# A two-layer decoder on eight cores: each core finishes only its own 128 tokens, the expert is chosen behind the down products, and loads, waits and order are cut finer

### What is the reference?

```python
x = x + attn0(layernorm(x))      # windowed causal attention, 16 heads of 8, rope, window 32
x = x + xattn0(layernorm(x), ctx)  # cross attention to 77 context tokens
x = x + ffn0(layernorm(x))       # 128 -> 512 -> 128, exact gelu
x = x + attn1(layernorm(x))      # linear causal attention, silu, rope, gate, layernorm
x = x + xattn1(layernorm(x), ctx)  # cross attention with padding mask
x = x + ffn1(layernorm(x))

def ffn1(x, ...):
    base = einsum('btd,de->bte', x, W_base) + b_base
    h = relu(einsum('btd,ndh->nbth', x, W_enc) + b_enc[:, None, None, :])       # 8 x 32
    recon = einsum('nbth,nhd->nbtd', h, W_dec) + b_dec[:, None, None, :]
    losses = mean((recon - x[None]) ** 2, axis=(2, 3))                          # over all 512 tokens
    top1 = argmin(losses, axis=0)
    adp = connected_idx[top1]
    mid = relu(einsum('btd,bdr->btr', x, W_down[adp]) + b_down[adp][:, None, :])  # 128 -> 64
    return base + einsum('btr,brd->btd', mid, W_up[adp]) + b_up[adp][:, None, :]
```

### Which lines change?

Every core finishes only the 128 tokens of its own quarter of the row. A selector `mine` (a 128x128 identity in the place of the own quarter, zeros elsewhere) picks their normalised rows, transposed, in `own_rows`, and adds their residual in `own_base`. The down products of all eight experts (4 matmuls of 128x128) are made before the choice; after it, ScalarE and VectorE scale two 128x128 blocks of `mid` each by 0 or 1, and TensorE sums all eight up products and the bias in one bank. One store of 64 KB takes the place of two of 128 KB, and the bias of the base goes into the last addition.

The identity is made by GpSimd. The input x comes laid out by partition; its first half and the four projection weights (256 KB) are loaded ahead of the second half, and the rest of pack a comes in two pieces (344 KB, 349 KB). The part of pack b for the second layer comes after pack c. Cross queries, maxima, gelu, ffn and transposes are split into single steps with their own waits, and the order on all engines is another; the two small weight products (`wo_mix`, `wg`) join the set-up of the cross attentions. The matmuls on zeros go from 103 to 81: up to the first projection from 15 to 20, after the last cross output from 21 to 3, and between them from 67 to 58.

```diff
 MASKED = -1e30
-WARM_START = 10
...
-PACK_A = dict(ident=P, wq=P, wq_sw=P, wk=P, wk_sw=P, wv=KVH * HD, head_mean=P, cos=S, sin=S,
+PACK_A = dict(wq=P, wk=P, wq_sw=P, wk_sw=P, wv=KVH * HD, head_mean=P, cos0=T, sin0=T, cos1=T, sin1=T,
               mix_d0=P, mix_d1=P, mix=2, wo=P, gain=1, in_group=REP, of_group=NG)
-PACK_B = dict(wq0=NG * P, wk0=NG * SPLIT, wv0=P, wo0=P, wq1=NG * P, wk1=NG * SPLIT, wv1=P, wo1=P, head_of=GH,
-              bq0=NG, bq1=NG, bk1=NG, bv1=P, same_head=NR * WIN, less=1)
+PACK_B = dict(wq0=NG * P, wk0=NG * SPLIT, wv0=P, wo0=P, wo1=P, head_of=GH, bq0=NG, bv1=P, same_head=NR * WIN, less=1,
+              wq1=NG * P, wk1=NG * SPLIT, wv1=P, bq1=NG, bk1=NG)
 PACK_C = dict(w1=FF, b1=NF, w2=NF * P)
 PACK_D = dict(wq=P, wq_sw=P, wk=P, wk_sw=P, wv=P, ln_w=1, ln_b=1, wo=P, causal=CH, head_block=P)
-PACK_E = dict(w_base=P, w_enc=NE * EH, w_down=NE * ER, b_dec=NE, w_dec=2 * P, w_decT=2 * P, same_expert=P,
-              of_expert=NE // 2, number=NE, falling=NE)
+PACK_E = dict(w_base=P, w_enc=NE * EH, w_down=NE * ER, w_up=NE * ER, b_down=NU, b_dec=NE, w_dec=2 * P, w_decT=2 * P, same_expert=P,
+              of_expert=NE // 2, number=NU + 1, falling=NE)
...
-        w_up = sb("w_up", [ER + 1, P, NE])
-        w_up_t = win_exp[1][0:ER + 1, 0:2, :].rearrange("p g k -> p (g k)").rearrange("p (e n) -> p e n", n=NE)
-        w_up_s = sb("w_up_s", [ER + 1, P])
-        mid = sbs("mid", [ER + 1, T])
+        chosen = sb("chosen", [P, NU + 1])
+        route_t = sb("route_t", [P, NU + 1, NE])
+        own_xT = sb("own_xT", [P, P])
+        mid = sb("mid", [P, NU, P])
+        own_out = sb("own_out", [P, P])
...
+                span = slice(where[first][0], where[last][1])
+                sp.dma_start(packs[key][0][:, span], d[f"pack_{key}"][:, span]).then_inc(signal, 16)
+
+            sp.dma_start(X[0][:, :, :], d["x"][:, 0, :, :]).then_inc(x_in[0], 16)
+            part_of("a", "wq", "wk_sw", pack_in["a"])
+            sp.dma_start(X[1][:, :, :], d["x"][:, 1, :, :]).then_inc(x_in[1], 16)
+            part_of("a", "wv", "sin0", half_tables_in)
+            part_of("a", "cos1", "of_group", tables_in)
             sp.dma_start(packs["m"][0][:, :], d["pack_m"]).then_inc(pack_in["m"], 16)
             sp.dma_start(ctxT[:, :], d["ctxT"]).then_inc(ctx_in, 16)
-            sp.dma_start(packs["b"][0][:, :], d["pack_b"]).then_inc(pack_in["b"], 16)
+            part_of("b", "wq0", "less", pack_in["b"])
             sp.dma_start(wg1T[:, :], d["wg1T"]).then_inc(small_in, 16)
             sp.dma_start(wg2[:, :], d["wg2"]).then_inc(small_in, 16)
             sp.dma_start(mask_u8[:, :], d["mask"]).then_inc(small_in, 16)
             sp.dma_start(conn_i[:, :], d["conn"].partition_broadcast(P)).then_inc(small_in, 16)
-            sp.dma_start(b_downT[:, :], d["b_downT"]).then_inc(small_in, 16)
+            sp.dma_start(b_up[:, :], d["b_up"]).then_inc(small_in, 16)
             sp.dma_start(b_enc[:, :], d["b_enc"]).then_inc(small_in, 16)
             sp.dma_start(rows[:, :, :], d["rows"].partition_broadcast(P)).then_inc(rows_in, 16)
             for key in ("c", "d", "e"):
                 sp.dma_start(packs[key][0][:, :], d[f"pack_{key}"]).then_inc(pack_in[key], 16)
-            sp.dma_start(w_up[:, :, :], d["w_up"]).then_inc(w_up_in, 16)
-            for b in HALVES:
-                sp.wait_ge(x_new[b], 6)
-                sp.dma_start(out[T * b:T * (b + 1)].rearrange("(c p) e -> p c e", p=P), X[b][:, :, :]).then_inc(stored, 16)
-            sp.wait_ge(stored, 16 * NB)
+                if key == "c":
+                    part_of("b", "wq1", "bk1", second_in)
+            sp.dma_start(mine[:, :, :], d["mine"]).then_inc(mine_in, 16)
+            sp.wait_ge(finished, 1)
+            sp.dma_start(out, own_out[:, :]).then_inc(stored, 16)
+            sp.wait_ge(stored, 16)
 
 
 
         @block.gpsimd
         def _(pool):
             pool.memset(zeros[:, :], 0.0).then_inc(zeros_set, 1)
+            pool.memset(ones[:, :], 1.0).then_inc(ones_set, 1)
+            pool.wait_ge(ones_set, 1)
+            pool.affine_select(ident, ones[:, :], pattern=[[-1, P]], compare_op=ALU.is_equal, fill=0.0, base=0,
+                               channel_multiplier=1).then_inc(ident_set, 1)
             for i, value in enumerate((1e-5, 1e-6, 4e-5)):
                 pool.memset(eps[:, i:i + 1], value).then_inc(eps_set, 1)
...
-            pool.wait_ge(biased[NB - 1], 4)
-            pool.wait_ge(w_up_in, 16)
-            pool.wait_ge(picked, CHOSEN)
-            pool.tensor_tensor(w_up_t[:, 0:P // 2, :], w_up[:, 0:P // 2, :],
-                               chosen[0:ER + 1, :].unsqueeze(1).broadcast_to([ER + 1, P // 2, NE]), ALU.mult
-                               ).then_inc(up_part, 1)
 
...
-            def middle(b):
-                act.wait_ge(down_ps[b], 1)
-                act.wait_ge(picked, DOWN_B)
-                act.activation(mid[b][0:ER, :], bank[b][1][0:ER, 0:T], ACT.Relu, bias=b_down_s[:, :]
-                               ).then_inc(mid_done[b], 1)
+            def copy_own():
+
+                act.wait_ge(own_ps, ROWS_PS)
+                act.activation(own_xT[:, :], bank[1][2][:, 0:P], ACT.Copy).then_inc(own_act, 1)
+
+            def middle(parts):
+                act.wait_ge(pack_in["e"], 16)
+                act.wait_ge(own_ps, DOWN_PS)
+                for c in parts:
+                    act.activation(mid[:, c, :], bank[1][3][:, tok(c)], ACT.Relu, bias=w("e", "b_down")[:, c:c + 1]
+                                   ).then_inc(own_act, 1)
+
+            def keep_chosen():
+
+                act.wait_ge(picked, CHOSEN)
+                act.wait_ge(own_act, MID_ACT)
+                for c in LAST:
+                    act.activation(mid[:, c, :], mid[:, c, :], ACT.Copy, scale=chosen[:, c:c + 1]).then_inc(kept_act, 1)
...
+            def cross_maxima(b, l, c, g):
                 if c == 0:
-                    dve.wait_ge(shift_set[b], 1)
-                for g in range(NG):
-                    dve.wait_ge(xa_ps[b], (NG * NC + 1) * l + NG * c + g + 1)
-                    dve.tensor_reduce(shift[b][:, c, g, 0:GH], bank[b][g][:, 0:GK].rearrange("p (h k) -> p h k", k=S2),
-                                      AX.X, ALU.max).then_inc(xa_max[b], 1)
...
             def weigh_gram():
                 dve.wait_ge(gram_w_done, GRAM_W)
-                dve.wait_ge(gram_done[0], 1)
-                dve.wait_ge(gram_done[1], 1)
+                dve.wait_ge(gram_done[0], 2)
                 for a in range(2):
+                    dve.wait_ge(gram_done[1], a + 1)
                     dve.tensor_tensor_reduce(gram_prod[:, a, :], bank[0][(2, 0)[a]][:, 0:GR], gram_w[:, a, :], 1.0, 0.0,
                                              ALU.mult, ALU.add, loss_gram[:, a:a + 1]).then_inc(loss_step, 1)
 
...
-            def choose_down():
+            def keep_chosen():
+
                 dve.wait_ge(picked, CHOSEN)
-                dve.tensor_tensor(w_down_t[:, :, :], w("e", "w_down").rearrange("p (r n) -> p r n", n=NE),
-                                  chosen[:, :].unsqueeze(1).broadcast_to([P, ER, NE]), ALU.mult).then_inc(picked, 1)
-                dve.tensor_tensor(b_down_t[:, :], b_downT[:, :], chosen[0:ER, :], ALU.mult).then_inc(picked, 1)
-                dve.wait_ge(picked, 6)
-                dve.tensor_reduce(w_down_s[:, :], w_down_t[:, :, :], AX.X, ALU.add).then_inc(picked, 1)
-                dve.wait_ge(picked, 7)
-                dve.tensor_reduce(b_down_s[:, :], b_down_t[:, :], AX.X, ALU.add).then_inc(picked, 1)
-
-            def choose_up():
-                dve.wait_ge(w_up_in, 16)
-                dve.tensor_tensor(w_up_t[:, P // 2:, :], w_up[:, P // 2:, :],
-                                  chosen[0:ER + 1, :].unsqueeze(1).broadcast_to([ER + 1, P // 2, NE]), ALU.mult
-                                  ).then_inc(picked, 1)
-                dve.wait_ge(picked, 10)
-                dve.wait_ge(up_part, 1)
-                dve.tensor_reduce(w_up_s[:, :], w_up_t[:, :, :], AX.X, ALU.add).then_inc(picked, 1)
-
-            def add_experts(b):
-                dve.wait_ge(biased[b], 4)
-                add_to_x(b, 3, 6)
+                dve.wait_ge(own_act, MID_ACT)
+                for c in FIRST:
+                    dve.tensor_scalar(mid[:, c, :], mid[:, c, :], chosen[:, c:c + 1], None, ALU.mult).then_inc(kept_dve, 1)
+
+            def finish():
+                dve.wait_ge(rows_in, 16)
...
             def start_warm():
                 keep_warm(bank[0][0], WARM_START)
-                pe.wait_ge(x_in[0], 16)
-                keep_warm(bank[0][0], 4)
-
-            def transpose_xn(b, ln):
-                for c in range(NC):
-                    pe.wait_ge(xn_done[b], NC * ln + c + 1)
-                    mm = pe.transpose(bank[b][0][:, tok(c)], norm_target(b, ln, c), ident)
-                mm.then_inc(xnT_ps[b], 1)
+
+            def transpose_xn(b, ln, c):
+                pe.wait_ge(xn_done[b], NC * ln + c + 1)
 ```

(201 more changed lines are left out.)

694 lines of the change are left out of this document (374 added, 320 removed).

### Where does the old version spend its time?

One profiled execution on the slowest core, in us unless ns is written; L12 is line 12 of the kernel. 1 busy time (PEld: TensorE's weight loads), 2 busy tenths in 40 slices (PEclk: granted clock), 3 DMA queues, 4 the chain that ended last, 5 costly groups with the idle time before them and its releaser, 6 DMA issues.

```text
span 147.6 us, 3403 instructions; the slowest of 8 cores (145.0 to 147.6 us)
## 1 busy us (share of the span) xinstructions
PE 136.5 (93%) x1370; PEld 91.4 (62%) x1383; DVE 92.4 (63%) x266; ACT 77.8 (53%) x177; POOL 19.5 (13%) x51
## 2 busy tenths in 40 slices
PE   6779999989999999999999999999979999899892
PEld 2257776857755755878867657666537555577551
DVE  1507999493894875448666886547988715420782
ACT  3225428269517869869676960125249788231020
POOL 8400000001006000110000643001010001010210
PEclk9999999999999999999999999999999999869999
DMA  4899970000000000000000000000000000000002
GB/s 75 200 300 341 369 215 3 4 4 0 2 0 4 0 0 0 0 4 0 0 0 0 7 0 4 4 4 0 0 0 0 4 0 0 0 0 4 0 4 71
DMA packets 2738, 6.00 MB, mean 41 GB/s; under 512 B 464, under 2 KB 1633, under 8 KB 2594
## 3 DMA queue, kind: packets, MB, share of 16 engines
q1 hardware_dynamic: 2722, 5.78, 13.0%
HBM read 5.52 MB, written 0.26 MB: 39 GB/s over the span
## 4 chain that ended last, share of the span: by engine, by line
PE 79%; DVE 11%; DMA 4%; issue 2%; ACT 1%; SPq 1%; DVEq 0%
PE bank L1149 13%; PE bank L1134 10%; PE bank L1321 5%; DMA pack_a<-in_pack_a 4%; PE bank L1342 4%; PE bank L1144 4%; PE bank L1330 4%; DVE shift L847 3%; PE bank L1299 3%; PE bank L1153 3%; PE bank L1489 3%; PE bank L1212 3%; PE bank L1227 3%; PE bank L1360 2%; PE bank L1433 2%
## 5 line engine op out<-in xcount | busy, mean ns | idle before, releaser
L1134 PE MATMUL bank<-zeros 128*128 128x512 bf16 x91 | 26.3, 406 | 1.9 <-POOL zeros L331 1.3
L360 POOL TENSOR_TENSOR X<-X,rows 128x256 f32<-128x256 f32 x8 | 5.8, 726 | 93.1 <-DVE xn L723 74.8
L1134 PEld LDWEIGHTS bank<-zeros 128*128 128x128 bf16 x103 | 10.4, 107 | 9.9 <-issue 2.4
L416 ACT ACTIVATE lnv<-mv,eps 128x2 f32<-128x2 f32 x14 | 4.2, 298 | 20.4 <-DVE mv L718 20.4
L847 DVE TENSOR_REDUCE shift<-bank 128x4 f32<-128x308 f32 x32 | 12.9, 471 | 1.0 <-PE bank L1299 0.9
L728 DVE TENSOR_TENSOR X<-X,bank 128x256 f32<-128x256 f32 x12 | 5.1, 421 | 9.0 <-PE bank L1153 6.8
L1321 PE MATMUL bank<-q_stack,k_stack 100*103 100x256 f32 (+1 forms) x48 | 10.0, 310 | 0.0
L838 DVE SCALAR_TENSOR_TENSOR q_stack<-bank,pack_b,q_stack 32x256 fp32r<-32x256 f32 x16 | 7.1, 476 | 4.5 <-ACT q_stack L487 4.4
L1299 PE MATMUL bank<-k_stack,q_stack 128*128 128x308 f32 x32 | 8.7, 354 | 0.1
L1321 PEld LDWEIGHTS bank<-q_stack,k_stack 100*103 100x103 f32 (+1 forms) x48 | 6.5, 169 | 3.6 <-ACT probs L500 1.5
L723 DVE TENSOR_SCALAR xn<-X,mv,rstd 128x128 f32<-128x128 f32 x20 | 6.1, 347 | 4.1 <-ACT rstd L419 4.0
(11 more groups left out here) (202 smaller groups left out, 278.8 us busy)
## 6 DMA issues: line engine op xcount, KB each, us to landing
pack_b<-in_pack_b SPq DMA_DIRECT2D x1, 1272.5 KB, 11.7
pack_e<-in_pack_e SPq DMA_DIRECT2D x1, 782.0 KB, 12.3
pack_a<-in_pack_a SPq DMA_DIRECT2D x1, 709.5 KB, 8.0
pack_c<-in_pack_c SPq DMA_DIRECT2D x1, 514.0 KB, 9.5
pack_d<-in_pack_d SPq DMA_DIRECT2D x1, 481.0 KB, 10.1
pack_a<-in_pack_a SPq DMA_DIRECT2D x1, 400.0 KB, 6.4
pack_m<-in_pack_m SPq DMA_DIRECT2D x1, 328.0 KB, 8.5
w_up<-in_w_up SPq DMA_DIRECT2D x1, 260.0 KB
```

The lines of the kernel that those rows point to most:

```text
L1134: pe.matmul(target[:, :], zeros[:, 0:P], zeros[:, :], start=True, stop=True)
```

### How fast was the old version?

| | us |
|---|---|
| time, median of 2 runs (148.54 to 149.84) | 149.19 |
| the profiled execution's own time | 149.34 |
| span of its slowest core (core 6) | 147.6 |
| spans of the eight cores | 145.0 to 147.6 |
| TensorE matmul busy | 136.5 (93%) |
| VectorE busy | 92.4 (63%) |
| ScalarE busy | 77.8 (53%) |
| GpSimd busy | 19.5 (13%) |
| chain that ended last: TensorE / VectorE / DMA | 79% / 11% / 4% |

### What was predicted before the run?

The prediction took TensorE to bound the kernel. From 149.2 us it subtracted 3.8 us at the end, 2.2 us at the start and 1.8 us for the order between, giving 141.4 us, between 138.3 and 145.0 us.

### What happened to the run time?

Faster: a run takes 5.8% less time than it did.

| | before | after |
|---|---|---|
| time, us (medians of the comparison; after 139.76 to 140.42) | 149.35 | 140.12 |
| ratio after to before, 95% interval | | 0.9425 (0.9394 to 0.9456) |
| span of the profiled execution's slowest core, us | 147.6 | 138.2 |
| spans of the eight cores, us | 145.0 to 147.6 | 136.6 to 138.2 |
| mean granted clock of the eight cores | 0.988 to 1.0 | 0.994 to 1.0 |

The change takes off 9.2 us, 5.7% (the medians here are those of the comparison with the kernel after; the 149.19 us stated for the kernel before was the median of two earlier executions).

A forecast was written before the change was run, and what follows sets the result against it.

The forecast's parts named there:

- 3.8 us at the end: From the choice's approach to the store: 4.6 us saved behind it, 1.0 us charged ahead, perhaps 0.2 us from the store.
- 2.2 us at the start: Up to the first projection: on-chip identity and earlier weights let it begin near 6.7 us, not 9.23 us; 2.2 us counted.
- 1.8 us in the order between them: Between start and end: nine matmuls on zeros leave, the new order leaves less to wait for; 1.8 us, least certain term.
- 4.6 us were forecast: Behind the choice: scalings, last up products and one addition take 1.6 us instead of 6.2 us.
- The eight added products: Ahead of the choice: four selecting and four down products cost 2.8 us, half filling gaps, base products leaving; 1.0 us charged.
- The smaller store: At the kernel's end: the smaller single store gains perhaps 0.2 us more.
- transpose and copy can end near 6.3 us: At the start: with the identity made on chip, the first half's transpose no longer waits until 8.22 us for pack a.
- The feared outcome: Both cross attentions: VectorE serves the wrong half first, TensorE waits; loses 7 us or more, ending near 150 us.

### Why was the prediction right in its range, and which of its terms were mis-sized?

The forecast was 141.4 us (138.3 to 145.0), 7.8 us less than before. Measured were 140.12 us against 149.35 us, 9.2 us less. It added up three terms: 3.8 us at the end, 2.2 us at the start, 1.8 us in the order between them. The first came out close, the second 1.7 us too large, the third 1.6 us too small, and a fourth part, the clock, was not in the sum. That the total came within 1.3 us is in part luck: the two errors cancel.

**Main cause.** The new end is the largest single part, about 4 us of the 9.2 us. The kernel before with the new end alone had undisturbed cores (cores whose mean granted TensorE clock was 0.994 or more) at a median span of 141.8 us against 145.7 us, 3.9 us less, and ran at 0.9713 of the time before (0.9614 to 0.9812). The gain lies behind the choice: from the known choice to the end of the last addition 6.2 us before (139.05 to 145.24 us), 2.0 us after (133.53 to 135.55 us). VectorE no longer multiplies and sums 128x512 and 65x1024 weights; it and ScalarE scale two 128x128 results each, in 0.49 and 0.69 us. With the same four down products moved behind the choice, that stretch took 4.5 us, and the kernel ran at 0.9533 of the time before instead of 0.9425.

**The end, forecast 3.8 us: the sum was close, two of its parts were not.** 4.2 us were gained behind the choice where 4.6 us were forecast. The eight added products were charged with 1.0 us. In the whole kernel after they cost nothing that could be seen: on cores at full clock it took 10.6 us from the last cross addition to the choice, against 10.8 us before. They stand where TensorE waited, the selection during the second half's normalisation and the down products while VectorE weighs the Gram sums; moving the down products away brought the choice forward by 0.55 us only, for a block of 1.05 us. A part of the charge was the size of the products: four down products took 1.05 us, where the prediction had 0.69 us for two. In the order of before, with the new end alone, they cost 0.3 us. The smaller store was to give 0.2 us; the span ended 2.5 us behind the last addition, against 2.3 us before, so a single store of 64 KB is no quicker than the second of two of 128 KB. The Trainium skill, "DMA: Bandwidth & Descriptors", section "Anatomy of one DMA — SWDGE (gpsimd) path", puts a fixed cost of about 2.0 us on a transfer that GpSimd starts, beside one that grows with the bytes. These were started by SyncE, and the trace agrees in kind: from issue to landing the store took 1.8 us with 128 KB and 2.2 us with 64 KB.

**The start, forecast 2.2 us: mis-sized, it gave about 0.5 us.** By the undisturbed cores the kernel before with the new loads and start alone took 145.2 us against 145.7 us; by the first projection of the eight cores the median went from 8.3 us to 8.1 us, and on the pair of cores compared by stretches from 8.01 us to 7.35 us. The step that failed is "transpose and copy can end near 6.3 us". The load was no longer awaited, but something else stood in its place: the input was ready at 5.44 us, and 17 matmuls on zeros stood ahead of the transpose, so that it ran at 6.40 us on one core and 7.91 us on another. On that other core they stood 0.43 us apart up to 7 us, though the profile gives a granted clock of 1.00 there. The sum for the start had no term for these zeros; the one price that the prediction had for a matmul on zeros, 1.94 us for nine, is 0.22 us each and comes from the middle of the kernel. The Trainium skill, "TensorE: Matmul & The Clock Gate", section "Wait — 56ns, not 53.3ns?", has 426.7 ns and 215.7 ns for a matmul of 512 columns with the array cold and warm (1.2 and 2.4 GHz). The spacings in the trace agree with both figures; the granted clock of the profile does not show the lower level at the start. With 4 zeros in place of 9 the undisturbed cores were indeed 1.5 us faster (136.1 against 137.6 us), and yet the kernel took 2.5 us more, since the clock then fell later on half of the cores. The later pieces of pack a are 336 KB and 453.5 KB by the profile, where the description of the change has 344 KB and 349 KB; they held up nothing, as TensorE waited for no load.

**The middle, forecast 1.8 us: right in kind, too small; it gave 3.4 us.** The forecast was read from the number of matmuls on zeros, 67 to 58, and this number is not a good measure: with the old order put back in the stretch around the feed-forward layer alone, 9 zeros more, the way from the first projection to the last cross addition took 2.7 us more (undisturbed cores: 140.0 us instead of 137.6 us). So most of the 3.4 us is made there; the other 0.7 us is placed by no run. The first half's normalisation and transpose no longer stand between the feed-forward layer and the next projections. The finer waits are the condition for that: with three of them made coarse and the order kept, TensorE stood idle for 1.0 us ahead of the second feed-forward output, and the same way took 1.5 us more (undisturbed cores: 139.7 us, 2.1 us more, but they had started late). The feared outcome, that the maxima and copies go to the wrong half first, did not come. In the second cross attention the first half got through faster (from addition to addition 21.3 us instead of 24.4 us) and the second half slower (23.8 us instead of 20.6 us), and TensorE's longest wait behind the start was 0.2 us, 0.8 us before.

**Not in the sum: the clock, about 1.1 us.** Undisturbed cores differ by 8.1 us (145.7 and 137.6 us); the times differ by 9.2 us, because a time is that of the slowest core. In the profiled execution of before, six of eight cores fell to the lower level for a while near 127 us (granted clock 0.72 from 126.4 to 130 us on the slowest core), which cost 1.3 us up to the choice. In the timed executions of after no core of 96 had a mean below 0.99. The gain depends on that: the old order in one stretch, the coarse waits and the fewer zeros each brought falls back, in 3 of 24, 24 of 32 and 8 of 16 cores. From the first projection on, a core with such a fall took about 4 us more than one without in the same execution (3.7 to 4.2 us in the three profiled ones).

**What stays open.** What makes the clock fall is not settled. TensorE was busy throughout: 10.00 of 10.00 us in the stretch in which the clock fell on one core and stayed up on another of the same execution. It goes with the moment at which a core gets there: with the coarse waits the six cores whose first projection began at 7.56 to 8.19 us fell and the two at 8.64 and 8.93 us did not; with 4 zeros the three at 7.22 to 7.48 us fell and the five at 6.48 to 7.19 us did not. In the kernel after, cores from 7.35 to 8.86 us did not fall, so the moment alone does not explain it. With the new start alone, put into the kernel before, no core fell in three executions, where 6 of 32 did before, and no reason was found in its trace. The three coarse waits were tried together; that nearly all of it is the feed-forward wait is read from the trace (1.3 of the 1.5 us were lost by the second half's feed-forward addition). The run with the old order also had 9 zeros more, and what they cost by themselves was not measured.

### What carries over to other kernels?

Where a choice selects weights, compute with all of them ahead of it if TensorE stands idle there, and let the choice scale the results: here the products cost 0.3 us or nothing in the gap, and the stretch behind the choice shrank by two thirds. Filler matmuls at the start of a kernel must be priced at the spacing that the trace shows there, here twice that of later ones and not visible in the granted clock, and be counted against the moment at which real work is ready. When eight cores run one program, compare edits by the cores whose clock stayed up as well as by the time of the slowest, or a fall of the clock is read as the edit's effect. Where the cores start real work at different moments, count from there: the cores that stay up may be the late or the early ones.

### What did the runs show of the hardware?

The granted clock fell in the middle of back-to-back work. It stood at 0.52 from 88 to 92 us on one core, while TensorE was busy for 4.00 of 4.00 us; what it had run was the linear attention's values, groups of 32 matmuls on 64x32 tiles of 64 columns. Up to 88 us it had been 1.00 on this core, and on another core of the same execution it stayed there; a group took 0.65 us at full clock and 1.08 us after the fall, and the fall cost the core about 4.2 us. The Trainium skill, "TensorE: Matmul & The Clock Gate", section "HAM oscillation — how this bites in real kernels", explains such falls by waits between bursts of matmuls. Here the rows show no wait in the stretch ahead of the fall (TensorE busy for 4.00 of 4.00 us from 84 to 88 us too), so the measurement decides: such a fall can come without one.

The granted clock of the profile is no guide to the first microseconds. It reads 1.00 from 0 to 8 us on a core on which matmuls on zeros of 512 columns stood 0.43 us apart up to 7 us, and such matmuls stood 0.22 us apart later.

A product of 64x8 elements took 1.23 us on VectorE in the kernel before, from 139.70 us, while GpSimd was in its own product of 65x512 for 1.68 us from 139.22 us; the sum over 64x8 that followed took 0.14 us. With the new start alone it took 1.23 us again, beside a GpSimd product of 1.33 us. That the two held each other up was not tested.
